# Rows split from the transposes' bank by ScalarE and VectorE, in a differential attention and expert kernel

**Trace summary.** The page is one execution under the profiler, slowest core; times in us unless marked ns, Lnnn a source line. Parts: engine busy times, 40 slices in busy tenths (PEclk is TensorE's granted clock), DMA queues, the critical chain, the costliest instruction groups (busy, mean ns, idle before and its releaser), DMA issues.

```text
span 1052.1 us, 15341 instructions
## 1 busy us (share of the span) xinstructions
PE 890.3 (85%) x4365; PEld 720.4 (68%) x4366; DVE 766.6 (73%) x1185; ACT 581.0 (55%) x1090; POOL 793.4 (75%) x875
## 2 busy tenths in 40 slices
PE   6789999999999999999999999999999741258710
PEld 5567778887887788778877887878788531146510
DVE  6678778877887878788778878888788548536504
ACT  3546667666766576656766666766676331124300
POOL 2567888887988798888888888888799753375881
PEclk9899999999999999999999999999999955569955
DMA  2000000000000000000000000100000142011334
GB/s 70 1 11 11 1 1 19 3 1 0 20 0 0 10 10 0 0 10 10 0 0 10 10 0 0 50 0 0 1 1 1 53 130 65 19 51 26 33 35 122
DMA packets 36000, 20.67 MB, mean 20 GB/s; under 512 B 4560, under 2 KB 34416, under 8 KB 35968
## 3 DMA queue, kind: packets, MB, share of 16 engines
q1 hardware_dynamic: 30336, 15.95, 5.4%
q0 software_dynamic: 5632, 4.33, 3.0%
HBM read 13.85 MB, written 6.42 MB: 19 GB/s over the span
## 4 chain that ended last, share of the span: by engine, by line
PE 53%; issue 18%; DVE 16%; POOL 5%; ACT 3%; DMA 2%; another core or an unknown queue 2%; DVEq 0%; POOLq 0%; ACTq 0%; SPq 0%
PE t_ps L1074 7%; DVE negmax L760 6%; PE ring_a L1007 5%; PE ring_b L1007 5%; PE ring_a L1009 5%; PE ring_a L1008 5%; PE ring_b L1009 4%; PE ring_b L1008 4%; PE u_ps L1007 4%; PE u_ps L1008 4%; PE u_ps L1009 4%; POOL acc_dram L500 3%; ACT prob L572 2%; PE o_ps L1007 2%
## 5 line engine op out<-in xcount | busy, mean ns | idle before, releaser
L459 POOL TENSOR_TENSOR at_lo<-at,at_hi 128x1024 fp32r<-128x1024 f32 x127 | 308.6, 2430 | 0.8
L572 ACT ACTIVATE prob<-ring_a,negmax 128x1024 f32<-128x1024 f32 x128 | 142.8, 1116 | 252.7 <-DVE negmax L760 252.7
L431 POOL TENSOR_TENSOR s1sq<-psum 128x1 f32<-128x1 f32 x127 | 104.2, 820 | 125.2 <-ACT at L580 123.1
L828 DVE SCALAR_TENSOR_TENSOR attn<-prob,coef 128x1024 f32<-128x1024 f32 x128 | 180.1, 1407 | 5.1
L760 DVE TENSOR_REDUCE negmax<-ring_b 128x1 f32<-128x1024 f32 x128 | 155.6, 1216 | 4.7 <-PE ring_b L1009 1.7
L760 DVE TENSOR_REDUCE negmax<-ring_a 128x1 f32<-128x1024 f32 x128 | 155.7, 1216 | 1.3 <-PE ring_a L1009 0.2
L572 ACT ACTIVATE prob<-ring_b,negmax 128x1024 f32<-128x1024 f32 x128 | 142.8, 1116 | 20.3 <-DVE negmax L760 17.8
L434 POOL TENSOR_SCALAR at_hi<-at 128x1024 fp32r<-128x1024 f32 x127 | 141.4, 1114 | 0.0
L1074 PE MATMUL t_ps<-ident,attn 128*128 128x128 f32 x1024 | 134.4, 274 | 3.5 <-DVE attn L828 3.1
L1074 PEld LDWEIGHTS t_ps<-ident,attn 128*128 128x128 f32 x1024 | 118.9, 141 | 26.2 <-DVE attn L828 12.1
L580 ACT ACTIVATE at<-t_ps 128x1024 f32<-128x1024 f32 x128 | 130.2, 1017 | 2.7 <-PE t_ps L1074 2.7
(11 more groups left out here) (241 smaller groups left out, 1709.8 us busy)
## 6 DMA issues: line engine op xcount, KB each, us to landing
at<-in_L_ffn_w SPq DMA_DIRECT2D x16, 256.0 KB, 3.2
xres<-in_L_attn_X SPq DMA_DIRECT2D x2, 512.0 KB, 4.5
wq_s<-in_L_attn_Wq SPq DMA_DIRECT2D x8, 128.0 KB, 2.1
wk_s<-in_L_attn_Wk SPq DMA_DIRECT2D x8, 128.0 KB, 2.2
wv_s<-in_L_attn_Wv SPq DMA_DIRECT2D x8, 128.0 KB, 2.1
wo_s<-in_L_attn_Wo SPq DMA_DIRECT2D x8, 128.0 KB, 2.4
acc_dram<-zero SPq DMA_DIRECT2D x1, 1024.0 KB, 5.1
xg_dram<-xres SPq DMA_DIRECT2D x2, 512.0 KB, 3.4
```

Source lines behind the costliest of these rows:

```text
L431: pool.tensor_tensor(s1sq[:, r % TPH:r % TPH + 1], s1, s1, ALU.mult).then_inc(s1sq_ready, 1)
L459: pool.tensor_tensor(at_lo[:, g, :, c], src, at_hi[:, g, :, c].bitcast(F32), ALU.subtract).then_inc(at_split, 1)
L572: act.activation(prob[:, par, m, :], ring[m][:, :], ACT.Exp, bias=negmax[:, par, m:m + 1], accum_out=sums).then_inc(prob_ready, 1)
L828: dve.scalar_tensor_tensor(out=attn[:, par, :], in0=prob[:, par, 1, :], scalar=coef[:, par:par + 1], in1=prob[:, par, 0, :], op0=ALU.mult, ...
```

**Starting point.**

| what | before |
|---|---|
| median of 3 runs | 1045.73 us (1043.45 to 1045.77) |
| profiled execution | 1053.84 us, span 1052.1 us |
| PE busy | 890.3 us (85%) |
| PEld busy | 720.4 us (68%) |
| POOL busy | 793.4 us (75%) |
| DVE busy | 766.6 us (73%) |
| ACT busy | 581.0 us (55%) |
| one exponential, 128x1024 (ACT, mean) | 1.12 us |
| one copy of t_ps, 128x1024 (ACT, mean) | 1.02 us |
| one high part, 128x1024 (POOL, mean) | 1.11 us |
| chain that ended last | PE 53%, issue 18%, DVE 16%, POOL 5%, ACT 3% |

**Computes.**

```python
# B, N, D = 2, 1024, 128; 8 heads, dh = 128; the fold of scores and values is per head
Q, K, V = proj(Wq), proj(Wk), proj(Wv)                     # two maps of 128 in Q and K, 256 in V
A1 = einsum('bhqd,bhkd->bhqk', Q1, K1) / sqrt(dh)
A2 = einsum('bhqd,bhkd->bhqk', Q2, K2) / sqrt(dh)
attn = softmax(A1) - lam * softmax(A2)                     # lam: one number per head
O = einsum('bhqk,bhkd->bhqd', attn, V)
O = O / sqrt(mean(O * O) + 1e-5) * rms_scale * (1 - LAMBDA_INIT)
x = layernorm(X + O.reshape(...) @ Wo.T)
# then: softmax gate over 8 experts, top 256 tokens per expert and batch,
# h = gelu(xin @ w1); y = (h @ w2) * top_p; scatter-add; x = layernorm(x + out)
```

**Change tried.** The transposed rows no longer go through a copy in SBUF: the transposes are made in two halves of 512 columns, into one half of t_ps, and ScalarE writes the high part and VectorE the low part of each straight from there. The other half of t_ps (x_ps) takes the projections and folds, 512 columns at a time. The second map is multiplied by its factor in place, columns 0 to 511 by ScalarE and 512 to 1023 by POOL with the factor's column repeated, and POOL adds the first map to it; VectorE only makes the factor. `attn` has four buffers. The second half's scores follow the output product and a half's transposes; the second exponential comes one slot after its scores. The lags grow: transposes 3 and 4 slots, u 8, o 13, and the tail has 13 slots. The squared sum's product with the epsilon is made for four slots at once.

The diff, cut to its core (most removed lines are in the listing above):

```diff
@@ -55,16 +55,21 @@
     assert LEVELS * LB == 30 and LEVELS % LEVELS_PT == 0
...
+    LAG_E = 1
+    LAG_C = 1
+    LAG_T1 = 3
+    LAG_T2 = 4
+    LAG_U = 8
+    LAG_O = 13
+    LAG_Y = 13
+    AB = 4
+    X_QB = {0: (0, 0), 1: (1, 0), 2: (0, 1), 4: (1, 1)}
+    X_M, X_WT, X_WP, AT_WW = 5, 6, 8, 13
+    X_QA = {9: (0, 0), 10: (1, 0), 12: (0, 1), 13: (1, 1)}
+    AT_LN = (21, 22, 23, 24, 25)
...
@@ -418,46 +425,37 @@
             def slot(h, i, first, last, tail):
                 t = TPH * h + i
...
+                r = i - LAG_Y
                 if exists(h, r, first) and r < TPH:
...
+                    tt, par = t - LAG_Y, r % 2
+                    pool.wait_ge(es1_ready, GPH * h + r // GT + 1)
                     pool.wait_ge(ssq_ready, tt + 1)
-                    pool.tensor_tensor(var_o[:, par:par + 1], ssq[:, par:par + 1], es1[:, par:par + 1],
+                    pool.tensor_tensor(var_o[:, par:par + 1], ssq[:, par:par + 1], es1[:, r % TPH:r % TPH + 1],
                                        ALU.add).then_inc(var_ready, 1)
                     need(pool, y_added, tt - 1)
                     pool.wait_ge(var_ready, tt + 1)
                     pool.tensor_tensor(fac[:, par:par + 1], var_o[:, par:par + 1], neg_half[:, 0:1],
                                        ALU.pow).then_inc(fac_ready, 1)
...
+                r = i - LAG_C
+                if exists(h, r, first) and r < TPH:
+                    ts, sp = t - LAG_C, r % 2
+                    s1, p2 = psum1[:, r % TPH:r % TPH + 1], prob[:, sp, 1, NC:N]
+                    pool.wait_ge(coef_ready, ts + 1)
+                    pool.tensor_tensor(p2, p2, coef[:, sp:sp + 1].broadcast_to([P, NC]), ALU.mult).then_inc(half_ready, 1)
+                    pool.tensor_tensor(s1sq[:, r % TPH:r % TPH + 1], s1, s1, ALU.mult).then_inc(s1sq_ready, 1)
+                    if r % GT == GT - 1:
+                        g4 = slice(r % TPH - GT + 1, r % TPH + 1)
+                        pool.wait_ge(s1sq_ready, ts + 1)
+                        need(pool, var_ready, ts + 1 - TPH)
+                        pool.tensor_tensor(es1[:, g4], s1sq[:, g4], eps_c[:, 0:1].broadcast_to([P, GT]),
+                                           ALU.mult).then_inc(es1_ready, 1)
+                    need(pool, t_ready, 2 * (ts - AB + 1))
+                    pool.wait_ge(half_ready, ts + 1)
+                    pool.wait_ge(scaled_ready, ts + 1)
+                    pool.tensor_tensor(attn[:, r % AB, :], prob[:, sp, 1, :], prob[:, sp, 0, :],
+                                       ALU.add).then_inc(attn_ready, 1)
...
@@ -536,57 +530,73 @@
...
             def slot(h, i, first, last, tail):
                 t = TPH * h + i
...
+                def at_high(half, lag):
+                    r = i - lag
+                    if exists(h, r, first) and r < TPH:
+                        ta, g = t - lag, (r // GT) % 2
+                        c = slice((r % GT) * P, (r % GT + 1) * P)
+                        act.wait_ge(t_ready, 2 * ta + half + 1)
+                        if half == 0 and r % GT == 0 and not (first and r // GT < 2):
+                            act.wait_ge(u_ready, GPH * h + r // GT - 1)
+                        act.activation(at_hi[:, g, half * GT:(half + 1) * GT, c],
+                                       t_ps[:, 0:NC].rearrange("p (k q) -> p k q", q=P),
+                                       ACT.Copy).then_inc(at_hi_done, 1)
+                def exponential(m, lag):
+                    r = i - lag
+                    if exists(h, r, first) and r < TPH:
+                        te, par, col = t - lag, r % 2, r % TPH
+                        need(act, negmax_ready, 2 * te + m + 1)
+                        need(act, attn_ready, te - 1)
+                        if m == 0:
+                            need(act, s1sq_ready, te - TPH + 1)
+                        sums = psum1[:, col:col + 1] if m == 0 else psum2[:, par:par + 1]
+                        act.activation(prob[:, par, m, :], ring[m][:, :], ACT.Exp, bias=negmax[:, par, m:m + 1],
+                                       accum_out=sums).then_inc(prob_ready, 1)
...
+                at_high(0, LAG_T1 + 1)
+                exponential(1, LAG_E)
+                if not tail and i - 1 in X_QB:
+                    q_round(h, "b", *X_QB[i - 1], x_ps)
+                if not last and i - 1 in X_QA:
+                    q_round(h + 1, "a", *X_QA[i - 1], x_ps)
+                r = i - LAG_U - 1
+                if r % GT == GT - 1 and exists(h, r, first) and r < TPH:
                     g = GPH * h + r // GT
                     need(act, u_ready, g + 1)
                     need(act, o_ready, GT * g)
                     act.activation(u_hi[:, :], u_ps[:, :], ACT.Copy).then_inc(u_hi_done, 1)
...
+                r = i - LAG_Y
                 if exists(h, r, first) and r < TPH:
...
+                    tt, par = t - LAG_Y, r % 2
                     act.wait_ge(o_ready, tt + 1)
                     need(act, var_ready, tt - 1)
                     need(act, ssq_ready, tt - 1)
                     act.activation(osq[:, par, :], o_bank(r, last)[:, 0:DV], ACT.Square,
                                    accum_out=ssq[:, par:par + 1]).then_inc(ssq_ready, 1)
+                at_high(1, LAG_T2)
+                exponential(0, 0)
+                r = i - LAG_C
+                if exists(h, r, first) and r < TPH:
+                    tc, par = t - LAG_C, r % 2
+                    act.wait_ge(coef_ready, tc + 1)
+                    act.activation(prob[:, par, 1, 0:NC], prob[:, par, 1, 0:NC], ACT.Copy,
+                                   scale=coef[:, par:par + 1]).then_inc(scaled_ready, 1)
...
@@ -745,31 +756,30 @@
             def slot(h, i, first, last, tail):
                 t = TPH * h + i
-                par = i % 2
                 def head_lambda():
                     need(dve, coef_ready, t)
                     dve.tensor_copy(neglam_h[:, :], neglam[:, bass.ds(h, 1)]).then_inc(lam_head, 1)
-                if i == 0 and not first:
-                    head_lambda()
                 def row_max(m):
+                    par = i % 2
                     dve.wait_ge(scores_ready, 2 * t + m + 1)
                     need(dve, prob_ready, 2 * (t - 2) + m + 1)
                     dve.tensor_reduce(negmax[:, par, m:m + 1], ring[m][:, :], axis=AX.X, op=ALU.max,
                                       negate=True).then_inc(negmax_ready, 1)
+                def at_low(half, lag):
+                    r = i - lag
+                    if exists(h, r, first) and r < TPH:
+                        ta, g = t - lag, (r // GT) % 2
+                        c, k = slice((r % GT) * P, (r % GT + 1) * P), slice(half * GT, (half + 1) * GT)
+                        dve.wait_ge(at_hi_done, 2 * ta + half + 1)
+                        dve.tensor_tensor(at_lo[:, g, k, c], t_ps[:, 0:NC].rearrange("p (k q) -> p k q", q=P),
+                                          at_hi[:, g, k, c].bitcast(F32), ALU.subtract).then_inc(at_split, 1)
+                at_low(0, LAG_T1 + 1)
                 if not tail:
                     row_max(0)
...
+                if not tail and i - 1 in X_QB:
+                    q_part(h, "b", *X_QB[i - 1], x_ps)
+                if not last and i - 1 in X_QA:
+                    q_part(h + 1, "a", *X_QA[i - 1], x_ps)
+                if not last and i - 1 == X_M:
...
+                r = i - LAG_C
+                if exists(h, r, first) and r < TPH:
+                    tc, par = t - LAG_C, r % 2
+                    need(dve, scaled_ready, tc - 1)
+                    need(dve, half_ready, tc - 1)
+                    dve.wait_ge(prob_ready, 2 * tc + 2)
+                    if r == 0:
+                        dve.wait_ge(lam_head, h + 1)
+                    dve.reciprocal(rs2[:, par:par + 1], psum2[:, par:par + 1]).then_inc(rs2_ready, 1)
+                    dve.wait_ge(rs2_ready, tc + 1)
+                    dve.tensor_scalar(coef[:, par:par + 1], rs2[:, par:par + 1], psum1[:, r % TPH:r % TPH + 1],
+                                      neglam_h[:, :], ALU.mult, ALU.mult).then_inc(coef_ready, 1)
+                at_low(1, LAG_T2)
+                if not tail:
+                    row_max(1)
                 r = i - LAG_Y
                 if exists(h, r, first) and r < TPH:
...
+                if i == 0 and not first:
+                    head_lambda()
...
@@ -1008,150 +1011,145 @@
...
-            def q_product(h, which, maps=(0, 1)):
+            def q_product(which, m, c, dst):
                 b = 1 if which == "b" else 0
...
+                cols = slice(b * N + c * NC, b * N + (c + 1) * NC)
+                three(dst, m_hi[:, m, :], m_lo[:, m, :], xt_hi[:, cols], xt_lo[:, cols]).then_inc(q_ready, 1)
...
             def slot(h, i, first, last, tail):
                 t = TPH * h + i
-                if not tail:
+                def scores(m, c):
                     b, qt = i // QT, i % QT
```

(204 more changed lines are left out.)

205 lines of the change are left out of this document (16 added, 189 removed).

**Estimate beforehand.** TensorE was taken to bound the attention heads; closing 60% of its gaps, 2.7 us a head or 21 us in eight, less about 5 us for filling and draining, made 16 us less: 1030 us, range 1016 to 1048 us.

**Outcome.** Faster: a run takes 2.9% less time than it did.

The changed kernel takes 1014.62 us (median of 4 runs, 1011.91 to 1017.37) against 1045.26 us of the kernel before: a ratio of 0.971, 95% interval 0.968 to 0.974, 30.6 us less. The forecast was 1030 us, with 1016 to 1048 us as its range.

A forecast was written before the change was run, and what follows sets the result against it.

The forecast's parts named there:

- what bounds, and which way: In the attention heads: TensorE sets the pace, the change adds nothing to it, other engines stay below 94 us; faster 0.77.
- 60% of 4.5 us a head: TensorE's small gaps in the attention heads: 60% of some 4.5 us would go, 2.7 us a head, 21 us in eight.
- sum by distances between starts: TensorE's matmuls in a head: sixteen slots 88 us, projections and small products about 6.4 us, together 94.4 us.
- filling and draining gives back about 5 us: At the pipeline's start and end: being three slots deeper costs about 5 us of the gain.
- the prediction's distances: On TensorE: six 512-wide matmuls start within 1.37 us, 0.228 us each; eight transposes take 0.88 us.
- The way it could have ended slower: Transposes' bank waits behind a 1.1 us exponential each slot; TensorE loses 0.5 us, not 0.28; about 1078 us; slower 0.15.
- Prices: Per slot: ScalarE's half-width copies 0.60 us each, VectorE's subtractions 0.69 us each, POOL's half product 1.2 us.

**Why the prediction was right in its direction and wrong in its size.**

**The main cause.** The kernel got 30.6 us faster because TensorE, which does the same matmuls as before, no longer waits in the attention heads from the second on: it is busy 100.00 of 100 us where it was 98.92, and a head takes 95.66 us instead of 99.92. Two things together do it. The projections and folds have a half bank of their own: with only these put back into the score banks the changed kernel took 1038.8 us, 24.2 us more, and 99.2 us a head. And VectorE no longer joins the two maps: with only that given back to it, beside the low parts that it now makes, the kernel took 1117.8 us and 108.7 us a head. Their shares don't add. With the projections in the score banks the rest of the change is worth 0.7 us a head (99.92 to 99.2); with no projections in either kernel, it is worth 2.7 us (91.58 to 88.86). Which part of the rest brings these 2.7 us stays open: POOL's relief, the second exponential one slot later and the transposes in halves were not tried one by one.

**Right: what bounds, and which way.** TensorE set the pace, the change added nothing to it, and all three other engines stayed below it. VectorE went from 80.6 to 81.0 us in 100, "no change" as forecast; ScalarE is at 77 us a head (80.7% of 95.66), forecast 79.

**Wrong: the term "60% of 4.5 us a head".** This is the step that failed: TensorE's small gaps were to close by 60%, 2.7 us a head, a share for which the prediction gave no ground. The change closed all of the gaps that the traces show, 4.25 us a head. That the gaps were put at 4.5 us, near that, is luck, as both ends were too low. The prediction had a head at 98.9 us, from 496 matmuls at 502 per 100 us, which is 98.8; by the starts of one instruction a slot it takes 99.92 us (a head has 500 records, since each of the four fold products without a transpose appears as two). The fully fed head is 95.66 us, where the sum by distances between starts said 94.4: without its projections it takes 88.86 us (the sum said 88), and with them 6.80 us more (6.4). From the second head to the last row's maximum the change won 29.5 us; the forecast was 21 for all eight heads. The prediction named waits for exponentials, for the factor and for the transposed block. Of the waits listed for TensorE's matmuls between 230 and 730 us before, 3.1 us are for exponentials, and 2.0 us are for two duties of VectorE that it had not named, the low part of u and the scaled output weights; the rest of the gaps shows in no list, only in the starts.

**Wrong: the term "filling and draining gives back about 5 us".** All of it together gained 4.7 us. The end did get 11.0 us longer (30.9 to 41.9), but the first head got 17.3 us shorter (102.3 to 85.1), which the prediction hadn't looked at, and the start 1.5 us later. In the first head of the kernel before, the slots in which a projection or the transposed weights went through a score bank took 6.8 to 9.3 us, and the others 5.3 to 5.9 us, although in the first slots TensorE has only scores and transposes to do, 3.6 us by the prediction's distances; the changed kernel's first two slots took 4.2 us each. With the projections back in the score banks the changed kernel's first head still took only 89.3 us: most of that gain comes from the rest of the change, and some is only put off, as the stretch from the last row's maximum to the last row added (812.75 to 843.6 us before, 767.5 to 809.4 us after) has 146 matmuls where it had 113.

**What these two terms make.** 21 less 5 was 16 us, so 1030 us; 29.5 plus 4.7 is 34.2 us between the traces, and the medians differ by 30.6, which gives 1014.6 us.

**The way it could have ended slower did not occur.** It had the transposes' bank wait behind an exponential in each slot. ScalarE waits for the transposes (101.4 us in all before its high parts). The transposes wait for VectorE's low part 7.2 us in the whole run, all of it in the first head and behind the last scores, and not at all between 230 and 730 us. The bank can become the narrow place, though: with the joining given back to VectorE the transposes waited 46 us in 500 for the low part, and a head took 108.7 us.

**Prices.** POOL's half product took 1.04 us (1.2 forecast). ScalarE's scaling of half a map from SBUF took 0.73 us, not the 0.60 us of its copies from PSUM. POOL was further relieved by a thing the prediction missed: its square of one column (128x1) went from 820 ns to 195 ns. The rows, before and then after (the tensor called psum is in SBUF):

```profile
L431 POOL TENSOR_TENSOR s1sq<-psum 128x1 f32<-128x1 f32 x127 | 104.2, 820 | 125.2 <-ACT at L580 123.1
```

```profile
L447 POOL TENSOR_TENSOR s1sq<-psum 128x1 f32<-128x1 f32 x128 | 25.0, 195 | 0.0
```

Before, in the slot at 403 us, it started while VectorE's joining product of two SBUF tensors ran (402.50 to 403.78 us) and ended with it (403.83). The Trainium skill, page "SBUF — State Buffer", section "Who interferes with whom", has VectorE and GpSimd share a pair of ports as an exclusive lock. The traces agree: in the changed kernel the square runs beside VectorE's maximum over ring_b, which reads PSUM, in 127 of 128 rows and never takes over 200 ns. With the joining given back to VectorE it took 0.19 us in the 86 rows in which it began within 0.05 us of the product, and in the 42 in which it began 0.06 us or more into the product it ended 0.05 us behind it.

**What to carry to other kernels.**

Where an engine is 98.9% busy with overlapping instructions, take its headroom from the distance between starts, slot by slot, and not from its busy share: here 4% of a head was to be won. The Trainium skill, page "Trainium Kernel Development and Optimization", section "Best Practices", would have the distance to the roofline judged by MFU and the weight loads' busy share, and not by matmul busy time. The trace agrees: the weight loads' share went from 80.5 to 84.6% while the matmuls' went from 98.9 to 100. Give side products a bank that the main loop never waits for, and put periodic hand-overs into slots where the engine that makes them has nothing else to do; and when a pipeline's depth is changed, sum the first round as well as the last.

**What the runs showed that was not expected.**

- One slot less of lag cost 10 us, 1025.0 against 1014.6. The end was 5 us shorter, but a later head took 2.0 us more, all of it in three slots where two duties of VectorE then met.
- The product of the second map with its factor need not be shared by ScalarE and POOL: 1015.3 us with the whole of it on ScalarE, at 87.8% busy.
- After a stall in the first head TensorE's granted clock fell. From 36 to 42 us of the kernel before it was 0.72 on average, 1.00 being 2.4 GHz and 0.5 the lower level of 1.2 GHz; TensorE had waited 2.41 us up to 37.41, and its next three 512-wide matmuls started over 1.44 us, 0.48 each, where 0.228 is the distance at the full clock. The changed kernel has 1.00 in that stretch.
